# Rotated attention: where the value products, the bias additions and the weight products stand among the projected pieces

### What does this kernel compute?

```python
def _L2_attn_ref(x, q_w, q_b, kv_w, kv_b, o_w):
    scale = HEAD_DIM ** (-0.5)                    # HEAD_DIM = 128
    q = (x @ q_w.T + q_b) * scale
    kv = x @ kv_w.T + kv_b
    k, v = (kv[..., :E], kv[..., E:])             # E = 512
    q = _rope(q)                                  # rotates the halves of every 128 channels
    k = _rope(k)
    scores = jnp.einsum('bse,bte->bst', q, k)
    attn = jax.nn.softmax(scores, axis=-1)
    o = jnp.einsum('bst,bte->bse', attn, v)
    return o @ o_w.T

x = x + _L2_attn_ref(_layernorm(x, axis=-1), ...)
```

### Which lines change?

The hunks below are of ORDER, GpSimd's program, ScalarE's program (VectorE's has the same edit) and VectorE's program. The list ORDER is rearranged. In the first batch each weight product stands behind a piece, from the fifth piece on. In the later batches a U stands behind every second piece. The two weight splits of v and o follow the second and third piece instead of the eighth. GpSimd takes its bias additions one with each U, not four at the first. The next batch's statistics (VectorE) and roots (GpSimd) move from U to the first score tile, ahead of its row maximum.

```diff
-    ORDER = [("T", 0, tt) for tt in range(TT)] + [("qk", 0, i) for i in range(len(QK))]
-    ORDER += [("vo", 0, c) for c in range(DC)] + [("const", 0, 0)]
+    ORDER = [("T", 0, tt) for tt in range(TT)] + [("qk", 0, i) for i in range(5)]
+    for c in range(DC):
+        ORDER.append(("vo", 0, c))
+        if c + 5 < len(QK):
+            ORDER.append(("qk", 0, c + 5))
+    ORDER += [("const", 0, 0)] + [("U", 0, tt) for tt in range(TT)]
     for b in range(NB):
-        ORDER += [("U", b, tt) for tt in range(TT)]
         for qt in range(TT):
...
         ORDER.append(("PV", b, TT - 1))
         if b + 1 < NB:
-            ORDER += [("qk", b + 1, i) for i in range(len(QK))]
+            for i in range(len(QK)):
+                ORDER.append(("qk", b + 1, i))
+                if i % 2:
+                    ORDER.append(("U", b + 1, i // 2))
...
             for kind, b, k in ORDER:
                 if kind in ("S", "PT", "PV"):
+                    if kind == "S" and k == 0 and b + 1 < NB:
+                        roots(b + 1)
                     table.run(pool)
...
-                elif kind == "U" and k == 0:
-                    if b == 0:
+                elif kind == "U":
+                    if b == 0 and k == 0:
                         pool.wait_ge(*read("const", 0, 0))
-                    for t in range(b * TT, (b + 1) * TT):
-                        pool.wait_ge(*c_xn(0, t + 1))
-                        pool.tensor_tensor(x[:, t * D:(t + 1) * D], x[:, t * D:(t + 1) * D], bo[:, :], ALU.add).then_inc(c_shift.sem, 1)
-                    if b + 1 < NB:
-                        roots(b + 1)
+                    t = b * TT + k
+                    pool.wait_ge(*c_xn(0, t + 1))
+                    pool.tensor_tensor(x[:, t * D:(t + 1) * D], x[:, t * D:(t + 1) * D], bo[:, :], ALU.add).then_inc(c_shift.sem, 1)
...
                     if k == NQK - 1:
                         finish(n)
-                        if b == 0:
-                            weight(2, "v")
-                            weight(3, "o")
+                    if b == 0 and k in (1, 2):
+                        weight(k + 1, "vo"[k - 1])
...
                 elif kind == "U":
                     dve.wait_ge(*c_uhi(0, b * TT + k + 1))
                     dve.tensor_tensor(U[1][:, k, :], bank(*key)[:, :], U[0][:, k, :].bitcast(F32), ALU.subtract).then_inc(J.frees(key), 1)
-                    if k == 1 and b + 1 < NB:
+                elif kind == "S":
+                    if k == 0 and b + 1 < NB:
                         statistics(b + 1)
-                elif kind == "S":
                     t = b * TT + k
                     dve.wait_ge(*full(*key))
```

### Where does the old version spend its time?

One profiled execution on the slowest core, in us unless ns is written; L12 is line 12 of the kernel. 1 busy time (PEld: TensorE's weight loads), 2 busy tenths in 40 slices (PEclk: granted clock), 3 DMA queues, 4 the chain that ended last, 5 costly groups with the idle time before them and its releaser, 6 DMA issues. The chain is left out here.

```text
span 3394.4 us, 46857 instructions
## 1 busy us (share of the span) xinstructions
PE 2989.6 (88%) x16388; PEld 2258.7 (67%) x16388; DVE 1996.2 (59%) x5348; ACT 1550.9 (46%) x3598; POOL 1019.8 (30%) x1143
## 2 busy tenths in 40 slices
PE   6999799997999968978788757998689999989999
PEld 5777678885666735446466646775367777768887
DVE  5666687775565554333747767664588777752121
ACT  5777566564666651134222244444455555531100
POOL 3656332222444430000156730000133233322222
PEclk9999899998999977988899878999799999999999
DMA  2000301101000030203100020003000000020000
GB/s 87 2 2 2 116 31 33 32 32 59 2 1 1 1 126 4 99 7 119 62 4 4 2 101 1 1 1 126 26 1 1 1 1 1 1 103 13 13 13 13
DMA packets 65872, 105.51 MB, mean 31 GB/s; under 512 B 9315, under 2 KB 29795, under 8 KB 65509
## 3 DMA queue, kind: packets, MB, share of 16 engines
q1 hardware_dynamic: 65222, 102.41, 8.6%
q0 software_dynamic: 416, 0.10, 0.0%
HBM read 89.75 MB, written 12.85 MB: 30 GB/s over the span
## 5 line engine op out<-in xcount | busy, mean ns | idle before, releaser
L661 POOL TENSOR_SCALAR a_P<-a_P,a_rec 128x512 f32<-128x512 f32 (+3 forms) x256 | 301.3, 1189 | 343.7 <-DVE a_rec L816 343.5
L402 ACT ACTIVATE tree_value<-tree_bit,table_lut,tree_step 128x256 f32<-128x256 uint8 x496 | 275.5, 595 | 136.1 <-DVE tree_value L416 71.4
L416 DVE COPY_PREDICATED tree_value<-tree_bit,tree_value 128x256 f32<-128x256 uint8 x434 | 233.6, 545 | 132.9 <-ACT tree_value L402 104.5
L732 ACT ACTIVATE a_P<-a_P,a_low 128x384 f32<-128x384 f32 (+3 forms) x512 | 281.7, 558 | 22.4 <-DVE a_low L810 22.3
L101 PE MATMUL bank<-f_xT_hi,f_w_hi 128*128 128x512 f32 (+1 forms) x704 | 276.0, 392 | 8.1 <-DVE f_w_lo L1153 8.1
L102 PE MATMUL bank<-f_xT_hi,f_w_lo 128*128 128x512 f32 (+1 forms) x704 | 275.5, 391 | 0.0
L103 PE MATMUL bank<-f_xT_lo,f_w_hi 128*128 128x512 f32 (+1 forms) x704 | 275.4, 391 | 0.0
L810 DVE CUSTOM_DVE_ANT_0 a_P<-bank,a_causal 128x384 f32<-128x384 f32 (+3 forms) x512 | 223.1, 482 | 59.5 <-PE bank L889 59.0
L1077 POOL CAST f_h_hi<-f_sg 128x512 fp32r<-128x512 f32 (+1 forms) x88 | 86.5, 983 | 546.3 <-DVE f_sg L1174 275.5
L739 ACT ACTIVATE a_PT<-bank 128x512 f32<-128x512 f32 x320 | 173.7, 594 | 80.6 <-PE bank L900 80.0
L1176 DVE TENSOR_TENSOR f_sg<-bank,f_sg 128x512 f32<-128x512 f32 (+1 forms) x44 | 30.4, 691 | 270.7 <-PE bank L103 270.7
(11 more groups left out here) (452 smaller groups left out, 7927.1 us busy)
## 6 DMA issues: line engine op xcount, KB each, us to landing
f_w_raw<-in_f_w SPq DMA_DIRECT2D x11, 768.0 KB, 12.6
f_w_raw<-table_w SPq DMA_DIRECT2D x11, 768.0 KB, 11.2
tree_idx<-in_f_idx SPq DMA_DIRECT2D x62, 128.0 KB, 2.1
table_w<-tree_value SPq DMA_DIRECT2D x62, 128.0 KB, 1.7
x_res<-in_x SPq DMA_DIRECT2D x4, 1024.0 KB, 10.9
m_piece<-in_m_wq SPq DMA_DIRECT2D x2, 2048.0 KB, 12.1
m_piece<-in_m_wo SPq DMA_DIRECT2D x2, 2048.0 KB, 8.7
m_piece<-in_m_w_gate SPq DMA_DIRECT2D x2, 2048.0 KB, 10.6
```

The costliest lines, as they stand in the source:

```text
L402: act.activation(prog.tree_value[(h + to) % 4][:, :], prog.tree_bit[h % 2][0][:, :], ACT.Identity, bias=prog.table_lut[:, 2 * k:2 * k + 1] ...
L416: dve.copy_predicated(prog.tree_value[(h + keep) % 4][:, :], prog.tree_bit[h % 2][bit][:, :], prog.tree_value[(h + other) % 4][:, :]).then ...
L661: last = pool.tensor_scalar(Pr[j][:, g, col:col + n], Pr[j][:, g, col:col + n], rec[:, j, i, g:g + 1], None, ALU.mult)
L732: last = act.activation(Pr[j][:, k, col:col + n], Pr[j][:, k, col:col + n], ACT.Exp, bias=low[:, j, i, k:k + 1], scale=-1.0, accum_out=tot ...
```

### What were the times without the change?

| | |
|---|---|
| time, median of 3 | 3400.1 us |
| the profiled execution: its time, its span | 3396.18 us, 3394.4 us |
| TensorE busy | 2989.6 us (88%) |
| VectorE busy | 1996.2 us (59%) |
| mean granted clock | 0.936 |
| first batch: first matmul of a q piece; last matmul of a k piece; first matmul of the weight products; first matmul of U | 1661.62; 1687.33; 1704.36; 1723.74 us |
| second batch: first q piece | 1760.45 us |
| VectorE: a low half of a rotated piece (L1494), Q and K | x32, mean 1647 and 1372 ns |
| VectorE: low half of a weight (L1489) | x4, 2.28 to 2.29 us |
| VectorE: low half of U (L1538) | x16, mean 686 ns |
| GpSimd: by_cos (L1394); bias addition (L1400) | median 1291 ns; median 1707 ns |
| GpSimd's four bias additions of the second batch | from 1791.87 us, 6.71 us |
| VectorE's statistics of the third batch | from 1802.23 us, 2.46 us and 0.38 us |

### What happened to the run time?

The edit hardly moved the run time (-0.23%).

| | before | after |
|---|---|---|
| median, 20 runs each | 3400.03 us (3396.08 to 3408.4) | 3391.96 us (3387.74 to 3403.89) |
| ratio | | 0.9977, 95% interval 0.9968 to 0.9986 |
| profiled execution: time, span | 3396.18, 3394.4 us | 3391.1, 3389.3 us |
| stage, from its first sine product (L1519, after L1524) to the next stage's first normalised tile (L1790, after L1794) | 1667.84 to 1997.72: 329.88 us | 1669.43 to 1992.70: 323.27 us |

A forecast was written before the change was run, and what follows sets the result against it. VectorE was taken to set the pace, leaving TensorE idle in the rotated attention. From 3400.1 us, 12 us for the later batches and 11 us for the first were subtracted, giving 3377 us, range 3364 to 3389 us.

The forecast's parts named there:

- the 23 us forecast: Whole change: 12 us from the later batches and 11 us from the first, taken off 3400.1 us.
- hide under the second score product: Statistics moved ahead of the first row maximum: claimed to hide under that product, with no term in the sum.
- Later batches: 4 us each.: Three later batches: value products between pieces fill TensorE's waits; about 5 us net, taken as 4 each, 12 in all.
- 9.0 us less a slow clock's 2.6 us: Later batches, behind VectorE's last piece: two products ending 9.0 us after it move forward; slower clock costs up to 2.6.
- 3.8 us had been said: VectorE's chain, later batches: takes in four low halves of U, 2.8 us, and perhaps one more collision, 1 us.
- First batch: 11 us: First batch: weight splits move into the chain, weight products fill it, and small waits vanish; gain 11 us.
- 6 us had been said: First batch: TensorE's wait ahead of the first weight product falls to some 6 us from 16.6 us.
- One more collision per batch, 1 us: VectorE's chain, later batches: perhaps one more collision with a GpSimd bias addition, costing 1 us.
- the rival of 3 us per bias addition: Later batches: spread additions hit all two-operand VectorE instructions, 12 us per batch less 2.9; 3401 to 3405 us; no separate chance.
- Less up to 2.6 us: Later batches: deduction if TensorE still waits long enough before the scores to fall to the lower clock.

### Why was the prediction wrong?

- **Main cause.** GpSimd holds up each later batch. It computes another layer's table in the scores, 32 us per batch, in a stretch of 26.2 us. The change moved the next batch's statistics and roots to the first score tile, and the table stands behind them on GpSimd, so it started level with the first row maximum, not 6.3 us ahead. The first cosine product came late in all three later batches: VectorE waited 8.05, 5.10 and 4.76 us for it, 17.9 us against 3.0 us before, which is 14.9 us more. With the statistics and roots put back at U and all else changed, the stage was 13.8 us shorter than with the whole change and the ratio to the kernel before 0.9938, not 0.9977: about 21 us of 3400 (13 to 30 us by the interval), near the 23 us forecast. With the table's steps cut to one per batch in both kernels, the change was worth 25.5 us of the stage by the traces and 21 us by the times (roughly 11 to 30 us).
- **The step that failed.** It was said that the statistics, now ahead of the first row maximum, hide under the second score product, and the sum put their move at nothing. On VectorE that nearly holds, under the first score product: in the second batch VectorE still waited 1.42 us for that product after the statistics, and only in the first batch did they put the row maximum off, by 1.4 us (59.11 us after the first sine product, 57.69 with the statistics back at U), 0.9 us of which came back before the next batch. But the roots and the table wait for them on GpSimd, and the prediction took GpSimd for free outside its bias additions; the 3.0 us wait for the cosine product in the second batch before was the sign that it was not.
- **"Later batches: 4 us each."** Value products were to fill VectorE's waits between the pieces. Measured -0.5, -1.2 and -0.4 us to the first row maximum: each took longer than before. With the table cut in both kernels the three batches gained 4.84, 4.28 and 3.99 us, so the 4 us hold where GpSimd is free, but in part by luck: the stretch behind the chain became 5.4 to 6.2 us shorter, where 9.0 us less a slow clock's 2.6 us had been said, and the chain itself only 1.3 us longer (34.77 to 36.10 us), where 3.8 us had been said.
- **"First batch: 11 us", with the weight products among the pieces.** Right: 11.9 us up to the second batch's first sine product. The wait ahead of the weight products was 5.8 us where 6 us had been said. With the first batch's part alone the stage was 13.8 us shorter, more than the whole change's 6.6 us.
- **What was left out at the end.** With the value products among the pieces, the row maximum comes sooner behind the last bias addition: the last batch's table began 13.6 us ahead of it before the change (1943.64 against 1957.21) and 10.8 us after (1938.54 against 1949.34). The table ended at 1972.0, when the last rows of x had been written at 1971.1; its store, issued at 1972.01 with 1.7 us to its landing, had then to land before the next stage could start. VectorE stood for 3.14 us there, against 0.32 us before the change and 0.32 us with the table cut. This is 2.8 us of the loss.
- **"One more collision per batch, 1 us", and the rival of 3 us per bias addition that slows VectorE.** Neither showed. VectorE's six groups of the chain (the two sine products, and sums and low halves of Q and K) were busy for 131.5 us before and 130.6 us after. With the four additions of a batch put together again behind the eighth piece, the ratio was 0.9980 and the chains within 0.3 us of the spread ones.
- **"Less up to 2.6 us" if TensorE still waits before the scores and falls to the lower clock.** It fell. After a wait of 7.0 us (table cut) the first score product's matmuls ran at 0.63 us, 0.39 us at full clock, with a granted clock of 0.58 from 1795 to 1801 us, the lower level of 1.2 GHz for most of it. Its twelve matmuls took 5.3 us from the first start to the next product's, where twelve at full clock took 2.7. The 4 to 5 us are what is left with that loss in them.

### What carries over to other kernels?

An instruction that moves in one engine's program takes along all that stands behind it in the programs of others: here 2.8 us of statistics on VectorE carried 32 us of GpSimd's filler work with them. Filler on an "idle" engine has a latest start as soon as its length comes near the stretch that it fills; compare the two (32 against 26.2 us), and look for the one short wait that already shows the limit. And cost each part of a change alone: here the first batch's part gave 13.8 us of the stage and the rest took 7.2 us back.

### What did the runs show of the hardware?

In these traces elementwise instructions on VectorE and GpSimd that run at the same time lengthen where VectorE's has two inputs in SBUF. VectorE's last piece in the kernel before, where GpSimd's four additions stand beside it:

```profile
1791.87 6.71 POOL L1400 TENSOR_TENSOR x_res<-x_res,a_bo 128x512 f32<-128x512 f32 x4
```

```profile
1794.15 1.63 DVE L1519 TENSOR_TENSOR a_by_sin<-a_flat,a_trig 64x512 f32<-64x512 f32 x1
1795.80 1.66 DVE L1520 TENSOR_TENSOR a_by_sin<-a_flat,a_trig 64x512 f32<-64x512 f32 x1
1797.49 1.64 DVE L1494 TENSOR_TENSOR a_KT_lo<-a_KT_raw,a_KT_hi 128x512 fp32r<-128x512 f32 x1
```

VectorE's instructions take 1.65 us for 0.69, and GpSimd's 1.68 us each. In the first batch the same four additions take 5.06 us, 1.27 us each. The one VectorE instruction beside them is a low half of U, which reads one operand from PSUM and stays at 0.69 us:

```profile
1725.02 5.06 POOL L1400 TENSOR_TENSOR x_res<-x_res,a_bo 128x512 f32<-128x512 f32 x4 [31.58 <-ACT a_bo L1449]
```

```profile
1727.70 0.69 DVE L1538 TENSOR_TENSOR a_U_lo<-bank,a_U_hi 128x512 fp32r<-128x512 f32 x1 [8.91 <-ACT a_U_hi L1452]
```

The Trainium skill, "SBUF — State Buffer", section "Who interferes with whom", says that a DVE instruction with two SBUF inputs contends with a GpSimd instruction that reads SBUF, and that one with at most one SBUF input (outside the 2-port modes) does not. The trace agrees, with 1.65 us beside an addition for two SBUF inputs and 0.69 us for one. With the statistics, which read one operand, put back between the pieces, the second batch's addition beside them took 1.29 us (from 1785.70), and the two before it, beside two-input work, 1.75 and 1.74 us.

Who starts first matters. A GpSimd instruction that starts ahead of VectorE's takes its usual time, and VectorE's takes about 1 us more, as here in the kernel before; an addition that starts while VectorE's is under way takes longer too, 1.74 us from 1776.41 with the statistics back at U.

```profile
1790.63 1.28 POOL L1394 TENSOR_TENSOR a_by_cos<-a_flat,a_trig 128x512 f32<-128x512 f32 x1 [2.47 <-ACT a_flat L1435]
```

```profile
1790.76 1.70 DVE L1494 TENSOR_TENSOR a_KT_lo<-a_KT_raw,a_KT_hi 128x512 fp32r<-128x512 f32 x1
```

What had not been expected is that the chain's loss depends neither on where the additions stand nor on whether they stand together: the four of a batch cost VectorE's chain the same either way (44.71, 41.91 and 41.05 us with them together, 44.50, 41.65 and 40.94 us with them spread).
